# Routed experts in 28 pairs of tiles with the weights stationary, then 15 single tiles

## The edit

The routed stage goes over 28 pairs of tiles and then 15 single tiles (28 x 2 + 15 = 71). The tables put whole pairs of one expert first and what is left, odd tiles and spare ones, behind. A pair loads 256 rows in one DMA. Gate and up of a pair have the weights of the expert as the stationary operand, 128 x 128 at a time, and the transposed rows of both tiles, 256 columns, as the moving one; their result is the transposed `hid`, which needs no transposes ahead of down. Gate and up come in two halves of the hidden width; between the halves TensorE transposes the rows of the next pair and multiplies down of the preceding pair. Two scatter-adds of one pair are issued without a wait between them, on two semaphores. The single tiles go as before.

```diff
+        def over_routed(eng, pair_step, single_step):
+            body = 4
+            whole = (pairs - 1) // body
             for t in range(-1, body):
-                step(t, t % RING)
+                pair_step(t, t % 2)
...
+            single_step(-1, RING - 1)
+            pair_step(pairs, pairs % 2)
+            for t in range(singles + 1):
+                single_step(t, t % RING)
```

SyncE, the loads:

```diff
+            def load_pair(t, b):
+                if not (isinstance(t, int) and t < 2):
+                    sp.wait_ge(w_step, 6 * (t - 1))
+                start = sp.value_load(...)
+                sp.dma_start(xr[:, 2 * b:2 * b + 2, :],
+                             routed_rows[bass.ds(start, 2 * P), :].rearrange("(i p) n -> p i n", p=P)).then_inc(pair_loaded[b], 16)
             def load_rows(t, u):
-                if not (isinstance(t, int) and t < RING):
-                    sp.wait_ge(w_step, 3 * (t - RING + 1))
+                sp.wait_ge(w_step, 3 * (paired + t - RING + 1))
...
```

TensorE:

```diff
+            def pair_transposes(t, b):
+                pe.wait_ge(pair_loaded[b], 8 * (t - b) + 16)
+                if not (isinstance(t, int) and t < 1):
+                    pe.wait_ge(pair_xT_low_ready, t)
+                for c in range(KC):
+                    for i in range(2):
+                        at0 = (2 * c + i) * P
+                        last = nc.tensor.transpose(ps_xrT[:, at0:at0 + P], xr[:, 2 * b + i, c * P:(c + 1) * P], ident)
+                last.then_inc(pair_xrT_psum, 1)
+
+            def pair_up(t, b, h, e):
+                if h == 0:
+                    pe.wait_ge(pair_xT_low_ready, t + 1)
+                if not (isinstance(t, int) and t < 1):
+                    pe.wait_ge(pair_hid_ready, 2 * t - 1 + h)
+                for gate, signal in [(1, pair_gate_psum), (0, pair_up_psum)]:
+                    dst = bank[2 * h + 1 - gate]
+                    for q in range(HC // 2):
+                        n0 = (h * (HC // 2) + q) * P
+                        for c in range(KC):
...
+                            for k, (part, rows_T) in enumerate([(0, pair_xT_high), (1, pair_xT_high), (0, pair_xT_low)]):
+                                last = nc.tensor.matmul(dst[:, q * 2 * P:(q + 1) * 2 * P],
+                                                        w[:, part * PIECE + n0:part * PIECE + n0 + P], rows_T[:, b, c, :],
+                                                        start=c == 0 and k == 0, stop=c == KC - 1 and k == 2)
+                    last.then_inc(signal, 1)
+
+            def pair_down(t, b):
+                e = expert_of(2 * t)
+                pe.wait_ge(pair_hT_low_ready, 2 * t + 2)
...
+            def pair_step(t, b):
+                e = expert_of(2 * t) if alive_pair(t) else None
+                if alive_pair(t):
+                    pair_up(t, b, 0, e)
+                if alive_pair(t + 1):
+                    pair_transposes(t + 1, 1 - b)
+                if alive_pair(t - 1):
+                    pair_down(t - 1, 1 - b)
+                if alive_pair(t):
+                    pair_up(t, b, 1, e)
```

VectorE, the order of a pair, and GpSimd:

```diff
+            def pair_step(t, b):
+                if alive_pair(t):
+                    pair_hidden(t, b, 0)
+                if alive_pair(t + 1):
+                    pair_rows_low(t + 1, 1 - b)
+                if alive_pair(t):
+                    pair_hidden_low(t, b, 0)
+                    dve.wait_ge(pair_loaded[b], 8 * (t - b) + 16)
+                if alive_pair(t - 1):
+                    for i in range(2):
+                        dve.wait_ge(pair_down_psum, 2 * (t - 1) + i + 1)
+                        weigh(2 * (t - 1) + i, 2 * (1 - b) + i)
+                if alive_pair(t):
+                    for i in range(2):
+                        row_weights(2 * t + i, 2 * t + i, 2 * b + i, t - 1)
+                    pair_hidden(t, b, 1)
+                    pair_hidden_low(t, b, 1)
...
+            def pair_step(t, b):
+                if alive_pair(t - 1):
+                    if not (isinstance(t, int) and t < 2):
+                        for i in range(2):
+                            pool.wait_ge(added[i], 16 * (t - 1))
+                    for i in range(2):
+                        add_rows(2 * (t - 1) + i, 2 * (1 - b) + i)
```

More of the change, by code:

```diff
@@ L21 @@
 PIECE = 512
+HALF = P // 2
 RANGE = 2.0 ** 15
@@ L47, in sizes @@
     routed = (2 * tokens + experts * (P - 1)) // P
-    return tokens, tiles, region, routed
+    pairs = -(-(2 * tokens // P - experts) // 2)
+    return tokens, tiles, region, routed, pairs
 def block_kernel(nc, x, x_t, w_qk, w_v, w_o, w_o_rows, norm_scale_col, rope, norm_scale, w_router, w_up, w_down, consts_f, consts_b,
@@ L53, in block_kernel @@
     dim = x.shape[1]
-    tokens, tiles, region, routed_tiles = sizes(batches, length, dim, experts, hidden)
+    tokens, tiles, region, routed_tiles, pairs = sizes(batches, length, dim, experts, hidden)
+    paired = 2 * pairs
+    singles = routed_tiles - paired
     per_batch = tiles // batches
@@ L61, in block_kernel @@
     assert experts == 8 and hidden == 512
+    assert paired <= HALF and singles <= HALF and paired % RING == 0
+    table_width = HALF + singles
     x_out = out[0:tokens, :]
@@ L184, in block_kernel @@
         padded_u = sb("padded_u", [P, experts], U32)
[L185 to L190, removed]
+        ntiles = sb("ntiles", [P, 2, experts], U32)
+        cum_prod = wo_rows[:, 1, 0:2 * experts * experts].rearrange("p (k e f) -> p k e f", k=2, e=experts)
+        cum = sb("cum", [P, 2, experts])
+        taken = sb("taken", [P, experts + 2])
+        takes = sb("takes", [P, experts + 1])
+        past = sb("past", [P, experts + 1])
+        past_n = sb("past_n", [P, experts + 1])
+        rest_region = sb("rest_region", [P, experts + 1])
+        next_region = sb("next_region", [P, experts + 1])
         jumps = sb("jumps", [P, 1])
@@ L196, in block_kernel @@
         spare = state[:, :, :, :].rearrange("p b c t -> p (b c t)")
-        expert_f, expert_u, start_u = [spare[:, k * routed_tiles:(k + 1) * routed_tiles] for k in range(3)]
+        expert_f, expert_u, start_u = [spare[:, k * table_width:(k + 1) * table_width] for k in range(3)]
         expert_u, start_u = expert_u.bitcast(U32), start_u.bitcast(U32)
@@ L219, in block_kernel @@
         hT_low = free[:, at + hidden // 2:at + hidden].bitcast(F16).rearrange("p (c t) -> p c t", c=HC)
+        pair_xT_high, pair_xT_low = [v_pad[:, k, :, :].rearrange("p h d -> p (h d)").bitcast(F16).rearrange(
+            "p (b c t) -> p b c t", b=2, c=KC) for k in range(2)]
+        pair_hT_high = phi[:, :, :].rearrange("p b n -> p (b n)").bitcast(F16).rearrange(
+            "p (b h c t) -> p b h c t", b=2, h=2, c=HC // 2)
+        pair_hT_low = xT[:, :, :, :].rearrange("p u c t -> p (u c t)").bitcast(F16).rearrange(
+            "p (b h c t) -> p b h c t", b=2, h=2, c=HC // 2)
         bank = [psum(f"bank{k}", [P, 512]) for k in range(8)]
@@ L322, in block_kernel @@
         table_ready = sem("table_ready")
+        edges_set = sem("edges_set")
+        pair_loaded = [sem(f"pair_loaded{b}") for b in range(2)]
+        pair_xrT_psum = sem("pair_xrT_psum")
+        pair_xT_high_ready = sem("pair_xT_high_ready")
+        pair_xT_low_ready = sem("pair_xT_low_ready")
+        pair_gate_psum = sem("pair_gate_psum")
+        pair_up_psum = sem("pair_up_psum")
+        pair_sgate_ready = sem("pair_sgate_ready")
+        pair_hid_ready = sem("pair_hid_ready")
+        pair_hT_high_ready = sem("pair_hT_high_ready")
+        pair_hT_low_ready = sem("pair_hT_low_ready")
+        pair_down_psum = sem("pair_down_psum")
         rows_loaded = [sem(f"rows_loaded{u}") for u in range(RING)]
@@ L337, in block_kernel @@
         y_ready = sem("y_ready")
-        added = sem("added")
+        added = [sem(f"added{i}") for i in range(2)]
         block = ctx.enter_context(nc.Block())
@@ L389, in low_pieces_of, with alive_pair, alive_single, single_column @@
             return before[-1:] + own[:-1]
[L391 to L398, removed]
+        def alive_pair(t):
+            return not isinstance(t, int) or 0 <= t < pairs
+        def alive_single(t):
+            return 0 <= t < singles
+        def over_routed(eng, pair_step, single_step):
+            body = 4
+            whole = (pairs - 1) // body
             for t in range(-1, body):
-                step(t, t % RING)
+                pair_step(t, t % 2)
             with eng.Fori(1, whole) as group:
                 for k in range(body):
-                    step(group * body + k, k % RING)
-            for t in range(whole * body, routed_tiles + 1):
-                step(t, t % RING)
+                    pair_step(group * body + k, k % 2)
+            for t in range(whole * body, pairs):
+                pair_step(t, t % 2)
+            single_step(-1, RING - 1)
+            pair_step(pairs, pairs % 2)
+            for t in range(singles + 1):
+                single_step(t, t % RING)
+        def single_column(t):
```

(166 more changed lines are left out.)

104 lines of the change are left out of this document (73 added, 31 removed).

## The computation

```python
x = x + attention(layernorm(x))                 # 16 heads of 16
xn = rms_norm(layernorm(x), norm_scale)
scores_topk, idx = top_k(xn @ w_router.T, 2)
weights = softmax(scores_topk)
up = moe_linear(xf, ids, w_up)                  # row i gets w_up[ids[i]], 1024 x 256
u, gate = split(up, 2)
h = u * silu(gate)
down = moe_linear(h, ids, w_down)               # 256 x 512
out = sum(down * weights, over the two experts)
return x + out
```

## Where the time went without the edit

| | before |
|---|---|
| median of 3 runs | 714.15 us |
| profiled execution, its own time | 712.39 us |
| span of its profile | 710.6 us |
| TensorE (PE) busy | 641.8 us, 90% |
| VectorE (DVE) busy | 474.6 us, 67% |
| ScalarE (ACT) busy | 378.0 us, 53% |
| GpSimd (POOL) busy | 332.3 us, 47% |
| gate and up, L1562, 852 products | 196.7 us busy, mean 381 ns |
| down, L1589, 852 products | 174.5 us busy (97.0 + 77.5), mean 273 ns |
| transposes of `hid`, L1329, 284 | 42.7 us busy, mean 273 ns |
| scatter-add, L1317, 71 | 110.3 us busy, mean 1554 ns |

### One profiled run, no edit

How to read it: one execution, slowest core, us unless ns; L and a number is a source line. 1 busy time by engine, 2 the same in 40 slices (tenths; PEclk the granted TensorE clock), 3 DMA queues, 4 the chain that set the end, 5 groups by cost and what they waited for, 6 DMA issues and landing times.

```text
span 710.6 us, 17170 instructions
## 1 busy us (share of the span) xinstructions
PE 641.8 (90%) x4756; PEld 416.5 (59%) x4757; DVE 474.6 (67%) x1451; ACT 378.0 (53%) x805; POOL 332.3 (47%) x331
## 2 busy tenths in 40 slices
PE   6999999999889988987299999999999999999992
PEld 3666665666656665655156666656665665666661
DVE  4767667888999999995345555556555555556551
ACT  1698887788878777786233333333333333333330
POOL 2554666767678766766413332332333333233332
PEclk9999999999999999999689999999999999999997
DMA  6845622212222221111323333333323333332332
GB/s 211 304 174 176 223 75 76 75 40 76 76 76 76 69 75 56 37 47 62 135 46 62 52 54 61 54 50 60 54 51 59 60 52 52 60 53 51 61 38 23
DMA packets 43273, 56.67 MB, mean 80 GB/s; under 512 B 5936, under 2 KB 38576, under 8 KB 42192
## 3 DMA queue, kind: packets, MB, share of 16 engines
q0 software_dynamic: 13344, 17.97, 14.7%
q1 hardware_dynamic: 25328, 23.51, 11.7%
q10 hardware_dynamic: 4544, 14.48, 5.6%
HBM read 32.59 MB, written 23.35 MB: 79 GB/s over the span
## 4 chain that ended last, share of the span: by engine, by line
PE 37%; DMA 13%; DVE 7%; issue 6%; ACT 2%; POOL 1%; ACTq 1%; POOLq 0%; DVEq 0%; SPq 0%
PE bank L1562 18%; DMA out<-attn,token_of 12%; PE bank L1589 9%; PE bank L1329 6%; PE bank L1431 1%; DVE rows L907 1%; PE bank L1334 1%; DVE down_sb L1024 1%; PE bank L1408 1%; DVE down_small L1030 1%; PE bank L1432 1%; ACT q_work L608 0%; DVE rot_parts L793 0%; DVE phi L805 0%; DVE den L826 0%
## 5 line engine op out<-in xcount | busy, mean ns | idle before, releaser
L1317 POOL DMA_INDIRECT out<-attn,token_of x71 | 110.3, 1554 | 245.2 <-DMA out<-attn,token_of 129.9
L1562 PE MATMUL bank<-up_sb,q_work 128*128 x852 | 196.7, 381 | 0.0
L1562 PEld LDWEIGHTS bank<-up_sb,q_work 128*128 128x128 f16 x852 | 83.6, 98 | 85.6 <-issue 1.6
L683 ACT ACTIVATE q_work<-bank 128x256 f16<-128x256 f32 x71 | 27.2, 383 | 166.3 <-PE bank L1329 166.3
L1589 PE MATMUL bank<-down_sb,q_work 128*128 x568 | 97.0, 273 | 1.5 <-DVE q_work L1147 1.5
L1142 DVE SCALAR_TENSOR_TENSOR attn<-bank,hid_scale,q_work 128x512 f32<-128x512 f32 x71 | 53.3, 751 | 65.2 <-PE bank L1562 65.2
L623 ACT ACTIVATE attn<-bank 128x512 f32<-128x512 f32 x128 | 66.1, 603 | 37.3 <-PE bank L1408 37.3
L1265 POOL DMA_INDIRECT routed_rows<-rows,slot_of x64 | 71.3, 1113 | 17.0 <-issue 15.0
L1589 PE MATMUL bank<-down_small,q_work 128*128 x284 | 77.5, 273 | 0.0
L692 ACT ACTIVATE q_work<-bank,unscale 128x512 f32<-128x512 f32 x71 | 48.8, 687 | 51.0 <-PE bank L1562 51.0
L1589 PEld LDWEIGHTS bank<-down_sb,q_work 128*128 128x128 f16 x568 | 55.5, 98 | 23.4 <-issue 1.7
(11 more groups left out here) (162 smaller groups left out, 1202.1 us busy)
## 6 DMA issues: line engine op xcount, KB each, us to landing
rot_parts<-routed_rows SPq DMA_DIRECT2D x71, 130.0 KB, 2.4
up_sb<-w_up ACTq DMA_DIRECT2D x8, 1024.0 KB, 5.2
xin<-x SPq DMA_DIRECT2D x32, 128.0 KB, 2.4
xT<-x_t SPq DMA_DIRECT2D x32, 128.0 KB, 3.1
down_sb<-w_down ACTq DMA_DIRECT2D x8, 512.0 KB, 7.1
out<-acc SPq DMA_DIRECT2D x32, 128.0 KB, 2.3
out<-attn,token_of POOLq DMA_INDIRECT x71, 3.8
routed_rows<-rows,slot_of POOLq DMA_INDIRECT x64, 2.9
```

The source lines that it names most:

```text
L1317: pool.indirect_dma_start(out=out[:, :], out_offset=bass.IndirectOffsetOnAxis(ap=token_of[:, u, :], axis=0), in_=y[:, u, :], in_offset=Non ...
L1562: last = nc.tensor.matmul(dst[b][:, :], rows_T[:, b, c, :], w[:, part * PIECE:(part + 1) * PIECE], start=k == 0, stop=k == len(products) - 1)
```

## On the chip

The changed kernel took 721.79 us, the median of 4 runs (719.25 to 724.2), beside 714.05 us for the kernel before (713.24 to 714.34, 4 runs). The profiled execution of the changed kernel took 719.25 us with a span of 717.4 us.

What follows compares the result with a forecast made beforehand. It took TensorE as the routed stage's bound before, then a loop of 8.73 us a pair: 28 x 0.77, about 21 us saved, less some 2 and about 1, about 18 net, 20 with hidden losses; 694 us, 684 to 704.

Steps and rivals of the forecast that it cites:

- TensorE alone would need 8.37 us a pair: Routed pairs: without the eight transposes of hidden, TensorE needs 8.37 us a pair where two tiles took 9.50.
- the weights loaded anew for every 256 columns cost nothing: Gate and up of a pair: 48 products of 256 columns each load new weights, charged at nothing.
- four transposes: Loop of a pair: the four row transposes that stay on TensorE, about 0.57 us by the share of 0.85.
- 24 down products: Loop of a pair: down on TensorE, put at 2.62 us, 2 x 1.31 us from two tiles.
- TensorE would not get there: Routed pairs: the next load follows row weights behind the weighing, so TensorE waits for rows about 0.4 us a pair.
- The loop would take 8.73 us: Routed pairs: transposes, down, second weighing, row weights, SyncE and landing sum to 8.73 us, a little over TensorE's 8.37.
- last product to the row weights: Loop of a pair: the second weighing of down products with its start, put at 0.65 us.
- two sets of row weights: Loop of a pair: row weights computed behind the weighing, 0.48 us each, 0.96 us together.
- landing, with TensorE's start: Loop of a pair: landing of the row load, estimated at 3.1 us for twice the rows, from 2.5 for one tile.
- Some 3 us once: Once per kernel: some 2 us for going from pairs to single tiles, about 1 us for longer tables and larger first load.
- The way in which it could be slower: Double load amid two scatter-adds lands in 4.5 us: loop 10.1 us a pair, kernel about 735 us; slower given 0.05.

## Review

### Why the prediction was wrong

The change leaves out the eight transposes of `hid` in each pair, but the kernel went from 714.05 to 721.79 us, because a pair is not paced by TensorE. It is paced by a loop through the load of its rows: the buffer for two pairs is handed back only after the down products and their weighing, and only then is the next load issued. That loop takes 9.70 us a pair on average, where two tiles took 9.56 us before, and 0.70 us of it comes from one late read of a number on TensorE, which the forecast had at nothing. The kernel with nothing changed but VectorE's order, the row weights (the last reads of the buffer) ahead of the weighing, took 685.2 us.

The prediction was 694 us, 27.8 us too low; 28 pairs, each 0.97 us longer than forecast, make 27.2 us of that. It went so, point by point:

- **TensorE alone would need 8.37 us a pair, and the weights loaded anew for every 256 columns cost nothing.** Right. With the row weights ahead of the weighing, a pair took 8.30 us: 0.44 for four transposes, 2.62 for 24 down products, 5.24 for 48 gate and up products (2 x 2.59 us for two tiles before), with TensorE busy 40.00 of 40.00 us. That the chain of waits in the kernel before is TensorE alone holds where the forecast read it, from 540 to 580 us; from 600 to 660 us the scatter-adds have 85.7% of it, though TensorE was busy 59.37 of the 60 us. The failure does not hang on this.
- **TensorE would not get there, because the next load waits for the row weights behind the weighing.** Right, and the trace shows each member of that loop in its order: transposes, down, weighing, row weights, SyncE, landing.
- **The loop would take 8.73 us.** This is the step that failed. The turn that the trace shows took 9.79 us, and the difference of 1.06 us decides the sign, since 9.56 us is what two tiles took before. The terms of that turn:

| term | predicted, us | measured, us |
|---|---|---|
| four transposes | 0.57 | 0.66 |
| gap ahead of down | 0 | 0.33 |
| 24 down products | 2.62 | 2.99 |
| last product to the row weights | 0.65 | 0.58 |
| two sets of row weights | 0.96 | 0.91 |
| SyncE | 0.83 | 0.86 |
| landing, with TensorE's start | 3.1 | 3.46 |
| sum | 8.73 | 9.79 |

- **The missing term is the expert's number.** The prediction took down's 2.62 us from a stretch in which TensorE never waited. In the loop, TensorE reads the expert's number for down only after the rows have come and been transposed. That costs the gap of 0.33 us and 0.37 us more for the products behind it, 0.70 us together. With the read put ahead of the wait for rows, both went, the loads came 0.71 us closer together, and the kernel took 703.8 us.
- **The landing was put at 3.1 us for twice the rows, from 2.5 us for one tile.** It took 3.4 us, or 3.46 up to TensorE's start, which is the other 0.36 us. Both the size and the scatter-adds count: with no scatter-add in flight, 130 KB landed in 2.0 us and 260 KB in 2.7; with scatter-adds in flight it was 2.5 and 3.4. The kernel without the scatter-adds of the pairs took 709.19 us in one run. Its loads are 9.20 us apart, and in that time TensorE, with the late read still behind the wait, had 9.25 us of its own work and gap.
- **Some 3 us once, for the change to single tiles and the longer start.** About right. The wait for the last split of `hid` cost TensorE 2.1 us once, and the start of the routed stage came 0.9 us later.
- **The way in which it could be slower** was the right loop with a landing of 4.5 us, because two scatter-adds are in flight. They did lengthen the landing, but by 0.7 us, to 3.4; the larger part of the miss, 0.70 of 1.06 us, is the late read, which this rival did not have.

With the mean of 9.70 us in place of 8.73, 28 pairs take 271.6 us, and with the 2.1 us at their end 273.7; the trace has 273.97, where 56 tiles took 267.60 before.

What in the late read holds back the first down products is not shown, only that moving the read takes the delay away, and that it is not seen where the rows come early. The slow products are not tied to this read alone: at the end of the pairs, where the read stands ahead of a wait of 2.1 us, the 24 products behind the wait took 3.04 us too. A kernel with both remedies, the row weights first and the early read, was not tried.

### What to carry to other kernels

When a change makes a ring shallower or its steps larger, write down the loop from one load to the next of the same buffer, with every wait and register read in it, and compare it with the time that the freed engine needs; here 8.73 us a pair on paper, 9% less than two tiles took, was 9.70 us on the chip, and the kernel lost 1%. Hand a buffer back as soon as its last reader can run: two sets of three small operations moved ahead of the weighing were worth some 36 us. On an engine's stream, put reads of registers ahead of the wait for data, not between the data and the work on it; here that was worth 18 us by itself.

### What the runs showed of the hardware

- Where a read of a number into a register of TensorE stood between a late wait and 24 products that use it in their addresses, there was a gap of 0.3 to 0.4 us and the products took 2.99 us, where 2.62 us is their pace. With the read ahead of the wait the gap was gone and they took 2.66 us. Where the wait was satisfied early, the same read in the same place cost nothing that the trace shows.
- Twice the bytes took a load of rows about a third longer: with no scatter-add in flight, 130 KB landed in 2.0 us and 260 KB in 2.7. Scatter-adds in flight added about as much: 130 KB landed in 2.5 us in the kernel before, with one scatter-add at a time, and 260 KB in 3.4 us with two to a pair.
- New stationary weights of 128 x 128 for every 256 moving columns cost next to nothing: 48 products took 5.24 us, and the 24 products of 512 columns of two tiles had taken 2 x 2.59 us.
